# Attention scores formed a second time with keys on the partitions, in place of transposed probabilities

**Profiler page.** The page is one execution under the profiler, slowest core; times in us unless marked ns, Lnnn a source line. Parts: engine busy times, 40 slices in busy tenths (PEclk is TensorE's granted clock), DMA queues, the critical chain, the costliest instruction groups (busy, mean ns, idle before and its releaser), DMA issues. The chain is left out here.

```text
span 2920.8 us, 50974 instructions
## 1 busy us (share of the span) xinstructions
PE 2734.3 (94%) x15264; PEld 2120.2 (73%) x15264; DVE 1833.2 (63%) x3832; ACT 2012.4 (69%) x3481; POOL 402.9 (14%) x487
## 2 busy tenths in 40 slices
PE   6899999999999999999999999759999999999999
PEld 5677776777777767767677777547778877778777
DVE  5656666656666666566665665466676766767664
ACT  5878777878788778777787877554565545655453
POOL 1011111111111111111111110121111111111110
PEclk9999999999999999999999999979999999999999
DMA  5233323333333333242333332232333223332231
GB/s 155 70 101 92 100 71 113 92 84 94 94 97 94 86 102 103 69 119 81 94 92 97 93 98 67 64 115 87 119 120 108 86 86 108 128 109 86 86 114 59
DMA packets 139064, 280.13 MB, mean 96 GB/s; under 512 B 37248, under 2 KB 37248, under 8 KB 138816
## 3 DMA queue, kind: packets, MB, share of 16 engines
q1 hardware_dynamic: 116688, 206.78, 23.4%
q0 software_dynamic: 22256, 72.12, 8.2%
HBM read 144.55 MB, written 33.55 MB: 61 GB/s over the span
## 5 line engine op out<-in xcount | busy, mean ns | idle before, releaser
L532 DVE CUSTOM_DVE_ANT_0 a_prob<-a_psS,a_maskb 128x512 f32<-128x512 f32 x1024 | 666.6, 689 | 678.5 <-PE a_psS L344 649.7
L465 ACT ACTIVATE a_prob<-a_prob,a_nbias 128x512 f32<-128x512 f32 x1024 | 731.9, 717 | 110.0 <-DVE a_nbias L532 95.8
L474 ACT ACTIVATE a_pT<-a_psT 128x1024 f32<-128x1024 f32 x512 | 523.8, 1023 | 112.3 <-PE a_psT L352 108.5
L352 PE MATMUL a_psT<-a_ident,a_prob 128*128 128x128 f32 x4096 | 540.5, 275 | 57.2 <-ACT a_pT L474 55.6
L352 PEld LDWEIGHTS a_psT<-a_ident,a_prob 128*128 128x128 f32 x4096 | 469.8, 141 | 136.4 <-ACT a_pT L474 72.2
L344 PE MATMUL a_psS<-a_k_stack,a_q_stack 96*128 96x512 f32 x1024 | 371.7, 441 | 20.4 <-DMA a_k_stack<-a_k_st_lo 13.4
L363 PE MATMUL a_psC<-a_pT,a_v 128*32 128x512 f32 x2048 | 235.0, 599 | 7.2 <-ACT a_pT L474 7.2
L852 PE MATMUL f_lin<-f_xnT_hi,f_w_hi 128*128 128x512 f32 x512 | 200.5, 392 | 13.3 <-DVE f_w_lo L1057 13.3
L852 PE MATMUL f_lin<-f_hT_hi,f_w_hi 128*128 128x512 f32 x512 | 207.1, 405 | 3.0 <-DVE f_hT_lo L1066 3.0
L852 PE MATMUL f_lin<-f_hT_hi,f_w_lo 128*128 128x512 f32 x512 | 202.4, 395 | 0.0
L852 PE MATMUL f_lin<-f_hT_lo,f_w_hi 128*128 128x512 f32 x512 | 202.3, 395 | 0.0
(11 more groups left out here) (147 smaller groups left out, 4828.2 us busy)
## 6 DMA issues: line engine op xcount, KB each, us to landing
f_raw<-in_L_ffn_W SPq DMA_DIRECT2D x128, 512.0 KB, 5.6
a_q_stack<-a_q_st_hi SPq DMA_DIRECT2D x512, 64.0 KB, 2.0
a_k_stack<-a_k_st_hi SPq DMA_DIRECT2D x512, 64.0 KB, 2.0
a_tile<-in_x POOLq DMA_DIRECT2D x96, 256.0 KB, 4.2
a_tile<-in_ctx POOLq DMA_DIRECT2D x64, 256.0 KB, 2.9
a_q_stack<-a_q_st_lo SPq DMA_DIRECT2D x256, 64.0 KB, 2.0
a_k_stack<-a_k_st_lo SPq DMA_DIRECT2D x256, 64.0 KB, 2.0
f_base<-x SPq DMA_DIRECT2D x16, 1024.0 KB, 5.6
```

What stands on the lines that cost most here:

```text
L352: mm = nc.tensor.transpose(psT[:, qt % 2, kt * P:(kt + 1) * P], prob[:, qt, kt * P:(kt + 1) * P], ident[:])
L465: nc.scalar.activation(prob[:, qt], prob[:, qt], ACT.Exp, bias=nbias[:, h % 2, qt:qt + 1], scale=-1.0, accum_out=rsum[:, qt, h:h + 1]).the ...
L474: nc.scalar.activation(out, psT[:].rearrange("p q (k c) -> p q k c", k=TT), ACT.Copy).then_inc(t_evac, 1)
L532: nc.vector.tensor_tensor_reduce(prob[:, qt], psS[:, qt % 2], maskb[:, qt], -SCALE, 3e38, ALU.add, ALU.min, nbias[:, h % 2, qt:qt + 1]).th ...
```

**Old kernel.**

- median of 3 runs: 2910.96 us
- span of the profiled execution: 2920.8 us
- TensorE matmul busy: 2734.3 us, 94%
- VectorE busy: 1833.2 us, 63%
- ScalarE busy: 2012.4 us, 69%
- GpSimd busy: 402.9 us, 14%
- 400 to 1000 us (attention): TensorE, VectorE, ScalarE, GpSimd busy: 577.89, 375.53, 468.92, 79.89 us
- granted TensorE clock there: 0.99

**Computes.**

```python
def _L0_xattn_ref(queries, keys, values, mask, Wq, bq, Wk, bk, Wv, bv, Wo, bo):
    q = split_heads(queries @ Wq + bq)
    k = split_heads(keys @ Wk + bk)
    v = split_heads(values @ Wv + bv)
    scores = jnp.einsum('bhqd,bhkd->bhqk', q, k) / jnp.sqrt(jnp.float32(HD))
    scores = jnp.where(mask, jnp.float32(-1000000000000000.0), scores)
    attn = jax.nn.softmax(scores, axis=-1)
    ctx = jnp.einsum('bhqk,bhkd->bhqd', attn, v)
    return ctx.transpose(0, 2, 1, 3).reshape(b, sq, d) @ Wo + bo
x = x + jnp.tanh(g_xattn[0]) * _L0_xattn_ref(_layernorm(x), ctx, ctx, mask, ...)
x = x + jnp.tanh(g_ffn[0]) * _L0_ffn_ref(_layernorm(x), ...)
```

**Patch.** Each pair of score tiles is still formed with queries on the partitions, but only for the row maximum (`unused` takes the other output). VectorE splits the negated maxima into an upper and a lower half and turns them into rows; small DMAs put these two rows under the stacked queries, and the stacked keys get two rows of ones. Four slots later a second matmul with 98 contraction rows forms the scores with keys on the partitions, less the maximum. It accumulates onto psX, which ScalarE has filled beforehand with the transposed mask times MASKED (-2^50). ScalarE takes the exponential straight from psX into pT. The row sums are added up over the key tiles by GpSimd and over partitions by matmuls with ones; VectorE forms and spreads the reciprocals with 32x32 block transposes. The scale is folded into Wq and bq. The mask is transposed once per batch by TensorE. The table of products, the order of loads and stores of GpSimd and the places of VectorE's jobs are new as well. psT gives way to psX, which takes two banks too.

```diff
-MASKED = -1e15
+MASKED = -2.0 ** 50
...
-        q_stack, k_stack = sb("q_stack", [BLK * HD, G, T], F32R), sb("k_stack", [BLK * HD, G, T], F32R)
+        q_stack, k_stack = sb("q_stack", [KS, G, T], F32R), sb("k_stack", [KS, G, T], F32R)
...
         PRODUCTS = {
+            0: [("q", 1, C, 4, ALL)], 1: [("k", 1, A, 0, 8)], 2: [("k", 1, A, 8, ALL)],
+            5: [("v", 1, B, 0, 9)], 6: [("v", 1, B, 9, ALL), ("v", 2, C, 0, 3)], 7: [("v", 2, C, 3, ALL)],
+            8: [("v", 3, B, 0, 9)], 9: [("v", 3, B, 9, ALL), ("wo", 0, A, 0, 6)],
+            10: [("wo", 0, A, 6, ALL), ("q", 2, C, 0, 3)], 11: [("q", 2, C, 3, 7)], 12: [("q", 2, C, 7, ALL)],
+            13: [("k", 2, B, 0, ALL)],
...
+        LAG = 4
+        AV_AT = {(8 * g + 11 + pair) % 32: (g, pair) for g in range(NG) for pair in range(2)}
+        R_AT = {14: 0, 24: 1, 30: 2, 6: 3}
+        SCALED = {15: 0, 26: 1, 31: 2, 7: 3}
+        MT_AT = {1: 0, 2: 1}
...
+            def maxima_rows(n, h):                              # SyncE queue
+                j = h % G
+                wait_apart(sp, nm_turned, n_head(n, h))
+                to = q_stack[MROW:KS, j].bitcast(F32).rearrange("p (t b r) -> p t b r", t=TT, b=G)
+                for b in range(G):
+                    sp.dma_start(to[:, :, b], nm_rows[b * HD:b * HD + 2].bitcast(F32)).then_inc(nm_in[j], 16)
...
+            def sums(n, h, pair):                               # GpSimd
+                if pair == 0:
+                    nc.gpsimd.tensor_tensor(psumP[:, j], pT[:, j, 0], pT[:, j, 1], ALU.add).then_inc(psumP_done, 1)
+                else:
+                    nc.gpsimd.tensor_tensor(psumP[:, j], psumP[:, j], pT[:, j, 2], ALU.add).then_inc(psumP_done, 1)
+                    nc.gpsimd.tensor_tensor(psumP[:, j], psumP[:, j], pT[:, j, 3], ALU.add).then_inc(psumP_done, 1)
...
-            def transposes(n, h, pair):
-                wait(pe, exp_done, n_tile(n, h, 2 * pair + 1))
-                wait(pe, t_evac, n_pair(n, h, pair) - 1)
-                for qt in (2 * pair, 2 * pair + 1):
-                    for kt in range(TT):
-                        mm = nc.tensor.transpose(psT[:, qt % 2, kt * P:(kt + 1) * P],
-                                                 prob[:, qt, kt * P:(kt + 1) * P], ident[:])
-                mm.then_inc(t_full, 1)
+            def scores_turned(n, h, pair):
+                j = h % G
+                if pair == 0:
+                    wait(pe, nm_in[j], 16 * G * n_group(n, h // G))
+                wait(pe, seeded, n_pair(n, h, pair))
+                for kt in (2 * pair, 2 * pair + 1):
+                    mm = nc.tensor.matmul(psX[:, kt % 2], k_stack[:, j, kt * P:(kt + 1) * P], q_stack[:, j],
+                                          start=False, stop=True, skip_group_check=True)
+                mm.then_inc(st_full, 1)
+            def mask_turned(n, pair):
+                for kk in range(2):
+                    for qt in range(TT):
+                        mm = nc.tensor.transpose(out[:, ...], maskb[:, qt, kt * P:(kt + 1) * P], ident16[:])
+            def row_sums(n, g):
+                for j in range(G):
+                    mm = nc.tensor.matmul(out[j * HD:(j + 1) * HD], ones[:], psumP[:, j], start=True, stop=True, ...)
...
-            def exponentials(i, h, pair):
-                for qt in (2 * pair, 2 * pair + 1):
-                    nc.scalar.activation(prob[:, qt], prob[:, qt], ACT.Exp, bias=nbias[:, h % 2, qt:qt + 1], scale=-1.0,
-                                         accum_out=rsum[:, qt, h:h + 1]).then_inc(exp_done, 1)
-            def keep_transposed(n, h, pair):
-                nc.scalar.activation(out, psT[:].rearrange("p q (k c) -> p q k c", k=TT), ACT.Copy).then_inc(t_evac, 1)
+            def exponentials(n, h, pair):
+                wait(act, st_full, n_pair(n, h, pair))
+                wait(act, av_full, n_av(n, g, pair) - 2)
+                wait(act, psumP_done, (n * H + h - G + 1) * (TT - 1))
+                nc.scalar.activation(pT[:, j, 2 * pair:2 * pair + 2], psX[:], ACT.Exp).then_inc(exp_done, 1)
+            def seed(n, h, pair):
+                wait(act, exp_done, n_pair(n, h, pair) - 1)
+                nc.scalar.activation(psX[:], maskT[:, 2 * pair:2 * pair + 2], ACT.Copy, scale=MASKED).then_inc(seeded, 1)
+            def keep_mask(n, pair):
+                nc.scalar.activation(maskT[:, 2 * pair:2 * pair + 2], psC[:].bitcast(BF16)..., ACT.Copy,
+                                     scale=1.0 / MASKED).then_inc(mt_done, 1)
...
             def maxima(i, h, pair):
-                    nc.vector.tensor_tensor_reduce(prob[:, qt], psS[:, qt % 2], maskb[:, qt], -SCALE, 3e38, ALU.add, ALU.min, ...)
+                    nc.vector.tensor_tensor_reduce(unused[:, qt % 2], psS[:, qt % 2], maskb[:, qt], -1.0, 3e38, ALU.add, ALU.min,
+                                                   nmax[:, qt:qt + 1]).then_inc(max_done, 1)
+            def maxima_rows(n, h):                              # VectorE
+                nc.vector.tensor_copy(nm_cols[:, :, 0], nmax[:]).then_inc(nm_hi, 1)
+                nc.vector.tensor_tensor(nm_cols[:, :, 1], nmax[:], nm_cols[:, :, 0].bitcast(F32), ALU.subtract).then_inc(nm_lo, 1)
+                wait(dve, nm_in[before], ...)
+                nc.vector.transpose(nm_rows[:]..., nm_cols[:]....to_broadcast([P, TT, HD // 2, 2])).then_inc(nm_turned, 1)
...
             def scaled(n, g):
+                nc.vector.transpose(rmat[:], lin[R_BANK[g]][:]).then_inc(r_turned, 1)
+                nc.vector.reciprocal(rcp[:], rmat[:].rearrange("p (c d) -> p c d", d=HD)[:, :, 0]).then_inc(rcp_done, 1)
+                nc.vector.transpose(rmat[:]..., rcp[:].unsqueeze(2).to_broadcast([P, T // HD, HD])).then_inc(r_spread, 1)
                 nc.vector.tensor_tensor(rmat[:], psC[:], rmat[:], ALU.mult).then_inc(a_scaled, 1)
```

More of the change, by code:

```diff
@@ L61, in attention_phase @@
     SCALE = float(HD) ** -0.5
+    MROW = BLK * HD
+    KS = MROW + 2
     assert T == 512 and D == 512 and G == 4 and TT == 4 and DT == 4
@@ L81, in attention_phase @@
         gate = sb("gate", [P, 2])
-        ident = sb("ident", [P, P])
+        ident, ident16 = sb("ident", [P, P]), sb("ident16", [P, P], BF16)
         tile = sb("tile", [P, TT, D])
-        spare = sb("spare", [P, 2, D])
-        to_add = [tile[:, t] for t in range(TT - 2)] + [spare[:, 0], spare[:, 1]]
-        mask8 = spare[:, 0].bitcast(U8).rearrange("p (t k) -> p t k", t=TT)
+        spare = sb("spare", [P, D])
+        to_add = [tile[:, 0], spare[:], spare[:], spare[:]]
+        mask8 = spare[:].bitcast(U8).rearrange("p (t k) -> p t k", t=TT)
         ctxT = halves("ctxT", [P, DT, T])
@@ L104, in attention_phase @@
         vare, rstd = sb("vare", [P, TT]), sb("rstd", [P, TT])
-        eps_c, mhalf = sb("eps_c", [P, TT]), sb("mhalf", [P, TT])
+        pow_c = sb("pow_c", [P, 2])
+        eps_c, mhalf = pow_c[:, 0:1], pow_c[:, 1:2]
         psS = ps("psS", [P, 2, T])
-        psT = ps("psT", [P, 2, T])
+        psX = ps("psX", [P, 2, T])
+        lin = [ps(f"lin{k}", [P, T]) for k in range(3)]
         psC = ps("psC", [P, T])
-        lin = [ps(f"lin{k}", [P, T]) for k in range(3)]
         consts_in = sem("consts_in")
@@ L121, in attention_phase @@
         mask_loaded, maskb_done = sem("mask_loaded"), sem("maskb_done")
+        mt_full, mt_done = sem("mt_full"), sem("mt_done")
         stacked = [sem(f"stacked{j}") for j in range(G)]
[L123 to L126, removed]
+        s_full, max_done = sem("s_full"), sem("max_done")
+        nm_hi, nm_lo, nm_turned = sem("nm_hi"), sem("nm_lo"), sem("nm_turned")
+        nm_in = [sem(f"nm_in{j}") for j in range(G)]
+        primed, seeded, st_full, exp_done = sem("primed"), sem("seeded"), sem("st_full"), sem("exp_done")
+        psumP_done = sem("psumP_done")
+        av_full, r_full = sem("av_full"), sem("r_full")
+        r_turned, rcp_done, r_spread = sem("r_turned"), sem("rcp_done"), sem("r_spread")
         a_scaled, a_hi, a_done = sem("a_scaled"), sem("a_hi"), sem("a_done")
@@ L169, in attention_phase @@
-            26: [("q", 0, 2, 8, ALL)], 27: [("k", 0, 1, 0, ALL)], 28: [("v", 0, 0, 0, 4)],
-            29: [("v", 0, 0, 4, 8)], 30: [("v", 0, 0, 8, ALL)], 31: [("q", 1, 2, 0, 4)],
-        }
[L174 to L180, removed]
@@ L228, in stack_head @@
                     sp.dma_start(k_stack[rows, j].bitcast(F32), k_st[K_HALF[b]][head].bitcast(F32)).then_inc(stacked[j], 16)
-            def body(i, prev, cur, nxt):
[L231 to L235, removed]
+            def maxima_rows(n, h):
[4 more added lines that the diff above has]
+                    sp.dma_start(to[:, :, b], nm_rows[b * HD:b * HD + 2].bitcast(F32)).then_inc(nm_in[j], 16)
+            def body(i, prev, cur, nxt):
+                for h in range(H):
+                    if cur:
+                        maxima_rows(i, h)
+                    if h + 2 < H:
+                        if cur:
+                            stack_head(i, h + 2)
+                    elif nxt:
```

(178 more changed lines are left out.)

180 lines of the change are left out of this document (97 added, 83 removed).

**Outcome.** Change in run time: +17.3%.

Four runs after the change took 3406.01 to 3431.93 us, median 3425.53 us, against 2910.03 us before (four runs). The ratio is 1.173, with a 95% interval of 1.168 to 1.177: 515 us slower.

The account below looks back on a forecast made before the run. TensorE bounds the attention phase; with the psX loop's 3.1 us floor, slots sum to 108 us. Adding about 4, about 3 and 1.7 gives 116.7 us per batch against 114.6, times 16: 34 us slower, 2,945 us, range 2,850 to 3,020.

Parts of the forecast that it names:

- serial loop: Attention phase, one psX: seed, two matmuls, exponential and next seed in series, 3.1 us per slot with about 0.3 us of hand-overs.
- Remaining DMA and bank waits: Attention phase: last term of the batch sum, 1.7 us of the 116.7 us per batch.
- 0.7 us per head for the maxima rows: VectorE in the attention phase: work gained for the maxima rows, about 0.7 us per head, beside its 689 ns maxima.
- TensorE's own saving: Attention phase: transposes traded for score matmuls, less row sums and mask transposes; some 4 us per batch, 70 us in all.
- VectorE's lateness: Attention phase: maxima rows and wide transposes meet other jobs, making VectorE late for scores in two banks, about 3 us per batch.

**Why the prediction was wrong.**

**The direction was right, the size was not.** The forecast was 34 us slower (2,945 us, range 2,850 to 3,020); the kernel became 515 us slower, 3,425.5 us. TensorE's idle time grew from 4.2 to 27.2 us per batch of 114.6 and 145.5 us. The direction was in good part luck: the forecast came out slower by a serial loop between ScalarE and TensorE, and the loss that was found has other causes.

**The step that failed** is the term "Remaining DMA and bank waits, 1.7 us" in a sum of 116.7 us per batch. It stood there without a reason, and it priced DMAs by their waits and never by the time that their issue takes. SyncE's queue issued six stacking DMAs per head, 0.63 us apart, 3.7 us of a head of 7.2 us. The change adds four small ones, 2.75 us, behind a wait for VectorE in the middle of the same queue. That makes 6.7 us of issues per head, which leaves the queue little room for its waits. With three of the four small ones left out the kernel took 3,288 us, 138 us less; with the six stacking DMAs put ahead of the four, and nothing else changed, it took 3,478 us, 52 us more. The Trainium skill, "Perfetto Trace Analysis", section "What "DMA-bound" means", counts an issuing engine whose track is solid with DMAs among the ways to be DMA-bound. The trace agrees in part: 6.7 us of issues in heads of 9.1 us (145.5/16) are not solid, as the queue waits for the other 2.2 us or so, and the 16 DMA engines were 27% busy.

**GpSimd was missing from the sum.** Its adds of probabilities (three per head, 1.3 us each) stretch VectorE's instructions: the median of a 128x4 cast was 792 ns with them and 170 ns with adds over 8 of 512 columns. VectorE's busy time then fell from 2,308 to 2,067 us, and the kernel took 3,263 us, 162 us less. The prediction's 0.7 us per head for the maxima rows was in truth 0.64 us undisturbed (0.17 + 0.16 + 0.31), and 1.26 us by the medians with the adds (0.79 + 0.16 + 0.31). The Trainium skill, "SBUF — State Buffer", section "Who interferes with whom", says that these two engines share a port pair. By it a VectorE instruction in a 2-port mode, which casts and `tensor_scalar` can enter, and a GpSimd instruction block each other for a whole instruction. One with two SBUF inputs contends with a GpSimd instruction that reads SBUF, and one with at most one SBUF input outside these modes does not contend. The trace agrees: casts reached 2,411 ns, the two-input addition 1,266 ns, while the 32x32 transposes of the maxima stayed at 311 to 315 ns and the maxima, one input in PSUM, at 687 ns. The longest cast is longer than any single add (at most 1,718 ns).

**The main cause of the measured outcome** is these two together, the issue time of the small DMAs and GpSimd's adds beside VectorE. With three of the four small DMAs left out and the adds over 8 columns the kernel took 3,126 us, so the two carry 300 of the 515 us, by 138 and 162 us, and add up.

**The loop on psX**, the one pair of PSUM banks that ScalarE seeds, TensorE adds to and ScalarE reads again for the exponential, was the prediction's main brake, at 3.1 us per slot. The durations were right, 1,025 and 1,028 ns against 1.05 us. But with the adds narrow and the small DMAs gone, a seed of 8 in place of 512 columns, 0.84 us shorter per slot or 430 us in all, gained only 20 us, less than runs differ. In the full kernel ScalarE spent 755 us waiting for TensorE's matmuls. The loop was mostly not what ended last; in the full kernel itself it was not shortened.

**TensorE's own saving**, 4 us per batch by the forecast, does not show in its busy time. With the adds narrow and the row DMAs away a batch of 127.1 us had 110.6 us of it busy, against 110.4 of 114.6 us before; the granted clock was 0.96 against 0.99. Group by group the saving is there. The busy time of the transposed probabilities before, and of the second scores in that run, over the whole phase:

```profile
L352 PE MATMUL a_psT<-a_ident,a_prob 128*128 128x128 f32 x4096 | 540.5, 275 | 57.2 <-ACT a_pT L474 55.6
```

```profile
L416 PE MATMUL a_psX<-a_q_stack,a_k_stack 98*128 98x512 f32 x1024 | 353.8, 428 | 23.9 <-ACT a_psX L567 23.8
```

With the reciprocals' transposes before, and the row sums and mask transposes after, the work that was exchanged fell from 36.4 to 28.2 us per batch. The instructions that both kernels have (first scores, projections, products with the values, input transposes) rose from 96.7 to 102.7 us. (Groups overlap in time, so only these differences can be read.) So the saving was paid back by unchanged instructions that took longer, at a lower granted clock; that the clock is the whole reason was not tested. In the full kernel 118.3 us are busy, at 0.89.

**What is left**, about 210 us, is partly shown. With the small DMAs gone, TensorE was idle 16.5 us of a batch against 4.2 before, and 12.3 us times 16 is 197 us. 37 us are the issue and landing of the stacks: k comes two slots before its first scores, and with two DMAs per head in place of six those 37 us went. Then TensorE's longest wait was for VectorE's maxima, 19.9 us in 600; the prediction had 3 us per batch for VectorE's lateness, blamed on the maxima rows and wide transposes. Three quarters of this wait fall at the first slot of a batch, where VectorE stands still for 3.0 us for no reason that the profile shows. The mask's way through psC shows 17 us of waits in 600 us, and tiles and halves that VectorE gives late show some 20 us. That these make up the remaining 170 us is read from waits; it was not tried. The later release of the stacks held the queue for 254.7 of the 600 us in that run, but TensorE did not wait for the stacks there, so no cost of it shows. A second queue for the maxima rows was not tried either.

**What to carry to other kernels.**

Count the issues of each DMA queue per unit of work and multiply them by the spacing that the trace shows: a queue has a busy share of its own, and here a DMA of 1 KB took as much of it as one of 64 KB. A wait in such a queue was next to free while the queue had room (7 us for the last one). With ten issues per head it was not, and another order only moved the wait and cost 52 us. Before work is moved to an idle GpSimd, look at which of VectorE's instructions run beside it: here casts and `tensor_scalar` of SBUF tiles were stretched several times, while the maxima, read from PSUM, kept their 687 ns. And a wait in a trace is not its price: 110 us of waits for the stacks were worth 37 us, as the next wait stood behind them.

**What the runs showed of the hardware.**

- A DMA of 2 partitions and 1 KB held SyncE's queue 0.69 us, one of 32 partitions and 64 KB 0.58 us, with starts 0.63 us apart. The larger of the two was not the dearer to issue.
- A VectorE instruction beside a GpSimd add over 512 columns can take many times its own duration: a cast 170 ns alone and up to 2,411 ns, a `tensor_scalar` of 128x512 477 ns and up to 1,720 ns. GpSimd's add itself ranged only from 1,256 to 1,718 ns.
- The mean granted clock was lower in runs in which TensorE was idle for more of the time, over 400 to 1000 us: 0.99 at 4% idle, 0.94 to 0.96 at 11 to 13%, 0.91 and 0.94 at 16 to 17%, 0.87 and 0.89 at 18 to 19%. The longest single wait of its matmuls in the kernel after was 3.9 us there.
- VectorE paused 2.0 us ahead of the first maxima of each batch in the kernel before, and 3.0 us in the run with two stacking DMAs per head, with no releaser in the profile.
